# The indices of a token gather: one load and copies on the chip, or a small load for each group of batches

## The chip, the core and the metric

The kernel runs on one core of a Trainium2 chip. A core has five engines with an instruction stream each: TensorE (PE in the rows; its weight loads are PEld), VectorE (DVE), ScalarE (ACT), GpSimd (POOL) and SyncE (SP), which here only issues DMAs. Engines wait for each other and for DMAs through semaphores. The metric is the device time of one execution in microseconds (us).

## The reference, cut to what matters

One layer of a language model is computed for 64 sequences of 256 tokens. The change touches the first step only: each token looks up 32 real and 32 imaginary features in two tables, these are projected to 256 columns, turned by a position phase, and the first 32 frequencies of each sequence are taken.

```python
real = freq_real_w[tokens]                     # tokens: 64 x 256, features: 32 + 32
imag = freq_imag_w[tokens]
...
x = freq_feat @ fte_w + fte_b
x = x * jnp.cos(pp) + jnp.roll(x, 1, axis=-1) * jnp.sin(pp)
residual = x
...
x_ft = jnp.fft.rfft(xb, axis=2, norm='ortho')  # the first 32 modes are used
```

What follows (mixing of the modes, an MLP, a delta-rule attention scan and a quantised layer) isn't touched.

## The kernel before

The program is a sequence of blocks with barriers between them. The first is `embed_and_transform`; it takes the span from 0 to about 205 us. It goes through the 64 batches (sequences) one by one, in 16 groups of four. `FLY = 4` batches have buffers at once, so batch b uses slot b modulo 4. Group 0 is batches 0 to 3. All order is written by hand, in one loop for each engine:

- GpSimd: for a group it copies the group's 128x8 indices from `ids`, which holds all of them in SBUF, to a half of `id_slot` (`copy_ids`, L264) and waits for that copy. Then for each batch it waits until TensorE has transposed batch b-4, which frees the slot (`rows_turned`), and issues two indirect DMAs of 128 rows each (`gather`, L273).
- TensorE: in its turn k it transposes the gathered rows of batch k (`turn_rows`, L445), projects batch k-1 (`project`, L453) and transforms batch k-2 (`transform`, L463). The order within a turn is fixed, so the projection of batch b stands behind the transposition of batch b+1.
- ScalarE copies the transposed rows (L404) and the modes (L409) out of PSUM.
- VectorE: `place` makes `by_cos`, `by_sin` and their sum `x` of a batch (L330 to L338), which raises `placed`.
- SyncE: at the head of each group it loads a sixteenth of the mixing matrices (`afno`, 512 KB, L242). Then for each batch it waits for `placed` and stores `x` as `residual` (L238).

Until batch 31, VectorE, ScalarE and TensorE also do pieces of a one-time preparation of later weights between batches (`prepare`). The two indirect DMAs of a batch raise `gathered[slot]`, on which TensorE's transposition waits:

```python
pool.wait_ge(rows_turned, done(b - FLY))     # gather(b), GpSimd
pool.sem_inc(gather_gate, 1)
for c in range(TH):                          # TH = 2
    pool.indirect_dma_start(rows[:, slot, c], None, d["table"], ...)
```

Of the kernel before, what the change touches and what calls it, by code (L numbers as in the profile page):

```python
# [10 lines left out]
INT32 = mybir.dt.int32  # L11
# [4 lines left out]
P = 128  # L16
SLOTS = 2
# [7 lines left out]
def done(n):  # L25

    return n + 1 + HEAD_START


def stored_to(n):  # L30

    return 16 * (n + 1)
# [112 lines left out]
def embed_and_transform(nc, d, dims, modes_sb, afno_sb, halves):  # L145
# [3 lines left out]
    B, T, D, M = dims["B"], dims["T"], dims["D"], dims["M"]  # L149
    TH, H2, F = T // P, D // P, 2 * M  # L150

    FLY = 4
# [6 lines left out]
    CHUNKS = H2 * (M // MODES_AT_ONCE) // (B // FLY)  # L159
    with ExitStack() as ctx:  # L160
        s = Scope(nc, ctx, "emb")
        ids = s.sb("ids", [P, B * TH], INT32)
        ident = s.sb("ident", [P, P])
        dft = s.sb("dft", [P, TH, 3 * M])
        pos = s.sb("pos", [P, TH, D])
# [8 lines left out]
        id_slot = s.sb("id_slot", [P, SLOTS, FLY * TH], INT32)  # L174
# [4 lines left out]
        x = s.sb("x", [P, FLY, TH, D])  # L179
# [5 lines left out]
        loaded = s.sem("loaded")  # L185
# [7 lines left out]
        soft_exp, soft_in, soft_ln = s.sem("soft_exp"), s.sem("soft_in"), s.sem("soft_ln")  # L193
        sin_in, sin_done = s.sem("sin_in"), s.sem("sin_done")
        weights_ready = s.sem("weights_ready")
        ids_copied = s.sem("ids_copied")
        gather_gate, turn_gate = s.sem("gather_gate"), s.sem("turn_gate")
        gathered = s.sems("gathered", FLY)
        rows_turned = s.sem("rows_turned")
        rows_copied = s.sem("rows_copied")  # L200
# [6 lines left out]
        matrices_loaded = s.sem("matrices_loaded")  # L207

        with nc.Block() as block:

            @block.sync
            def _(sp):
                sp.dma_start(ids[:], d["ids"]).then_inc(loaded, 16)
                sp.dma_start(ident[:], d["ident"]).then_inc(loaded, 16)
                sp.dma_start(dft[:], d["dft"].rearrange("(c p) m -> p c m", p=P)).then_inc(loaded, 16)
                sp.dma_start(pos[:], d["pos"][0:T, :].rearrange("(c p) n -> p c n", p=P)).then_inc(loaded, 16)
                sp.dma_start(fte_a[:], d["fte_w"]).then_inc(loaded, 16)
                sp.dma_start(fte_b[0:M, :], d["fte_w"][M:F, :]).then_inc(loaded, 16)
                sp.dma_start(fte_b[M:F, :], d["fte_w"][0:M, :]).then_inc(loaded, 16)
                sp.wait_ge(padded, 1)  # L220
                sp.dma_start(weights[F:F + 1, :], d["fte_bias"].rearrange("(a n) -> a n", a=1)).then_inc(loaded, 16)
                for h in range(2):
                    part = slice(h * M, (h + 1) * M)
                    sp.dma_start(col[part, 0:1], d["mode_weights"].rearrange("(n a) -> n a", a=1)).then_inc(loaded, 16)
                    sp.dma_start(col[part, 1:2], d["phase"].rearrange("(n a) -> n a", a=1)).then_inc(loaded, 16)
                for slot in range(FLY):
                    sp.sem_inc(stored[slot], 16)
                sp.dma_start(cols[:], d["cols"]).then_inc(weights_loaded, 16)
                sp.dma_start(w1_whole, d["w1"].rearrange("(c p) n -> p c n", p=P)).then_inc(weights_loaded, 16)
                sp.dma_start(wp_whole[:, 0:4 * H2 * D].rearrange("p (k c n) -> p k c n", k=4, c=H2),  # L230
                             d["wp"].rearrange("k (c p) n -> p k c n", p=P)).then_inc(weights_loaded, 16)
                sp.dma_start(wp_whole[:, 4 * H2 * D:NW].rearrange("p (c n) -> p c n", c=H2),
                             d["wab"].rearrange("(c p) n -> p c n", p=P)).then_inc(weights_loaded, 16)

                def store(b, slot):

                    sp.wait_ge(placed, done(b))
                    sp.dma_start(d["residual"][bass.ds(b, 1)].rearrange("a p c n -> p (a c) n"), x[:, slot])\  # L238
                        .then_inc(stored[slot], 16)

                with sp.Fori(0, B // FLY) as i:
                    sp.dma_start(afno_sb[:, bass.ds(i * CHUNKS, CHUNKS)],  # L242
                                 d["afno"][bass.ds(i * CHUNKS, CHUNKS)].rearrange("c p g r n -> p c g r n"))\
                        .then_inc(matrices_loaded, 16)
                    for slot in range(FLY):
                        store(i * FLY + slot, slot)
                sp.wait_ge(matrices_loaded, 16 * (B // FLY))
                for slot in range(FLY):
                    sp.wait_ge(stored[slot], stored_to(B // FLY))

            @block.gpsimd
            def _(pool):
                nc.gpsimd.memset(rows_t[F:P], 0.0).then_inc(ones_set, 1)
                pool.wait_ge(ones_set, 1)
                nc.gpsimd.memset(rows_t[F:F + 1], 1.0).then_inc(ones_set, 1)
                pool.wait_ge(ones_set, 2)
                nc.gpsimd.memset(halves.ones[:], 1.0).then_inc(ones_set, 1)
                pool.wait_ge(loaded, 12 * 16)
                pool.wait_ge(ones_set, 3)

                def copy_ids(i, half):

                    pool.wait_ge(rows_turned, done((i - 1) * FLY - 1))
                    nc.gpsimd.tensor_copy(id_slot[:, half], ids[:, bass.ds(i * (FLY * TH), FLY * TH)]).then_inc(ids_copied, 1)  # L264
                    pool.wait_ge(ids_copied, i + 1)

                def gather(b, half, slot):

                    pool.wait_ge(rows_turned, done(b - FLY))
                    pool.sem_inc(gather_gate, 1)  # L270
                    for c in range(TH):
                        n = slot * TH + c
                        pool.indirect_dma_start(rows[:, slot, c], None, d["table"],  # L273
                                                bass.IndirectOffsetOnAxis(id_slot[:, half, n:n + 1], axis=0))\
                            .then_inc(gathered[slot], 16)

                with pool.Fori(0, B // FLY // SLOTS) as k:
                    for half in range(SLOTS):
                        copy_ids(k * SLOTS + half, half)
                        for slot in range(FLY):  # L280
                            gather((k * SLOTS + half) * FLY + slot, half, slot)

            @block.vector
            def _(dve):
# [1 line left out]
                dve.sem_inc(placed, HEAD_START)  # L286
                dve.sem_inc(products, HEAD_START)
                nc.vector.memset(weights[F:P], 0.0).then_inc(padded, 1)
                dve.wait_ge(loaded, 12 * 16)

                step(nc.vector.tensor_scalar(col[:, 2:3], col[:, 0:1], -1.0, None, ALU.mult))
                step(nc.vector.tensor_tensor(col[:, 3:4], col[:, 0:1], col[:, 2:3], ALU.min))
# [138 lines left out]
            def _(pe):  # L431
                pe.sem_inc(rows_turned, HEAD_START)
                pe.sem_inc(projected, HEAD_START)
                pe.sem_inc(transformed, HEAD_START)
                pe.wait_ge(loaded, 12 * 16)
                pe.wait_ge(ones_set, 3)
                pe.wait_ge(weights_ready, 1)

# [1551 lines left out]
def layout(inputs):  # L1990

    x = np.asarray(inputs["x"])
    B, T = x.shape
# [12 lines left out]
    afno = np.zeros((H2, M, 2, per, bs, per, bs), np.float32)  # L2006
    for part, w in enumerate((tok["afno_wr"], tok["afno_wi"])):
# [3 lines left out]
    G = MODES_AT_ONCE  # L2011
    afno = afno.reshape(H2 * M // G, G, 2, P, P).transpose(0, 3, 1, 2, 4)
    out = {
        "ids": np.ascontiguousarray(x.astype(np.int32).reshape(B * (T // P), P).T),
        "ident": np.eye(P, dtype=np.float32),
        "dft": dft.astype(np.float32),
        "idft": np.concatenate([idft, idft], 0).astype(np.float32),
# [56 lines left out]
def program(nc, d, dims):  # L2074
    B, D, M = dims["B"], dims["D"], dims["M"]
    d = dict(d)
    for name, shape in scratch_shapes(dims).items():
        d[name] = nc.dram_tensor(f"scratch_{name}", shape, FP32).ap()
    with ExitStack() as ctx:
        mixed_sb = Scope(nc, ctx, "mixed").sb("modes", [P, D // P, B, 2, M])  # L2080
        halves = Halves(Scope(nc, ctx, "halves"), mixed_sb, dims)
        with ExitStack() as inner:
            first = Scope(nc, inner, "first")
            modes_sb = first.sb("modes", [P, D // P, 3 * M, B])
            afno_sb = first.sb("afno", [P, (D // P) * (M // MODES_AT_ONCE), MODES_AT_ONCE, 2, P])
            embed_and_transform(nc, d, dims, modes_sb, afno_sb, halves)
            mix_modes(nc, dims, modes_sb, afno_sb, mixed_sb)
        layers(nc, d, dims, mixed_sb, halves)
    with ExitStack() as ctx:
        late = Scope(nc, ctx, "late")  # L2090
        kept, qs = late.sb("kept", [P, 2048]), late.sb("qs", [P, 4])
        delta_scan(nc, d, dims, kept, qs)
        finish(nc, d, dims, Constants(kept, dims), qs)
# [14 lines left out]
```

## Time and profile before

| | us |
|---|---|
| Median of 3 runs | 3897.47 (3895.95 to 3898.99) |
| The profiled execution, its own time | 3899.39 |
| Its span, from the first instruction to the last | 3897.6 |
| GpSimd: first gather starts, last gather starts | 9.27, 193.35 |
| SyncE: the last store of `residual` is issued | 202.85 to 203.19 |
| TensorE: the next block's first matmul | 206.15 |

The mean granted clock of TensorE over the span is 0.977 of full speed. The first block is about a twentieth of the span. It is read best from the timeline, where each engine's instructions stand with the time they started (counted from the span's start), how long they took, the idle time just before, and what ended it. A row of issues is marked SPq; an x4 there joins four.

### The profile page before, as it was taken

How to read it: one execution, taken by the hardware profiler on the slowest of the kernel's cores; microseconds unless marked ns; L12 is line 12 of the kernel's file. 1: busy time of each engine (PE TensorE's matmuls, PEld its weight loads, DVE VectorE, ACT ScalarE, POOL GpSimd, SP SyncE). 2: the span in 40 equal slices, each digit the busy share in tenths (PEclk: the TensorE clock that was granted, in tenths of full speed). 3: DMA queues.
4: the chain of work that ended last, by engine and by line, in shares of the span. 5: the costliest groups of instructions: out<-in, count | busy, mean ns of one | idle time of the engine just before them, and what ended most of it. 6: DMA issues, size and time to landing. Idle time of an engine off the chain costs nothing. (4 is left out here: it accounts for less than half of the span.)

```text
span 3897.6 us, 62334 instructions
## 1 busy us (share of the span) xinstructions
PE 3583.1 (92%) x15631; PEld 2275.7 (58%) x15631; DVE 3267.2 (84%) x4490; ACT 2107.4 (54%) x4287; POOL 2425.0 (62%) x2914
## 2 busy tenths in 40 slices
PE   6868999999999999669999999999999999999698
PEld 5655565555556556335555555555555555566587
DVE  7745777777677677679999999999999999999598
ACT  3215666666666666544454554454545545545474
POOL 6713433433333333168888888888888888877474
PEclk9989999999999999879999999999999999999899
DMA  5511334333333333430011110111101111100795
GB/s 159 158 47 44 83 66 82 83 66 79 85 66 78 87 66 75 85 112 24 24 46 32 33 38 24 46 32 33 42 19 46 32 43 32 22 18 0 235 306 172
DMA packets 647540, 275.08 MB, mean 71 GB/s; under 512 B 544929, under 2 KB 585634, under 8 KB 647458
## 3 DMA queue, kind: packets, MB, share of 16 engines
q1 hardware_dynamic: 620162, 251.37, 24.9%
q10 hardware_dynamic: 23200, 18.61, 1.9%
q0 software_dynamic: 4096, 4.20, 0.6%
q8 instruction: 27, 0.44, 0.0%
q14 instruction: 55, 0.45, 0.0%
HBM read 137.80 MB, written 136.31 MB: 70 GB/s over the span
## 5 line engine op out<-in xcount | busy, mean ns | idle before, releaser
L1481 ACT ACTIVATE scan_S<-scan_S,scan_alpha 128x256 f32<-128x256 f32 x2048 | 790.1, 448 | 849.1 <-DVE scan_Sq L1564 540.4
L1354 POOL TENSOR_TENSOR scan_uk<-scan_u,scan_qk 128x512 f32<-128x512 f32 x1024 | 1106.1, 1101 | 78.9 <-POOL scan_u L1344 69.5
L1711 PE MATMUL scan_S<-scan_uk,scan_ident 128*128 128x512 f32 x2048 | 1027.4, 617 | 53.8 <-ACT scan_S L1481 32.5
L1723 PEld LDWEIGHTS scan_p_o<-scan_Sq,scan_ident 128*128 128x128 f32 x4096 | 780.1, 190 | 323.6 <-issue 243.4
L1723 PE MATMUL scan_p_o<-scan_Sq,scan_ident 128*128 128x256 f32 x4096 | 969.0, 380 | 0.0
L1554 DVE TENSOR_TENSOR scan_Sk<-scan_S,scan_qk 128x1024 f32<-128x1024 f32 x512 | 626.2, 1223 | 34.3 <-PE scan_S L1711 33.5
L1558 DVE TENSOR_REDUCE scan_r<-scan_Sk 128x64 f32<-128x1024 f32 x512 | 626.8, 1224 | 17.6
L1564 DVE TENSOR_TENSOR scan_Sq<-scan_S,scan_qk 128x1024 f32<-128x1024 f32 x512 | 620.9, 1213 | 2.0 <-PE scan_S L1711 1.9
L1711 PEld LDWEIGHTS scan_S<-scan_uk,scan_ident 128*128 128x128 f32 x2048 | 344.7, 189 | 474.1 <-POOL scan_uk L1354 361.8
L1034 PE MATMUL lay_p_y<-lay_w,lay_hid 128*128 128x256 f32 x2048 | 457.2, 381 | 33.1 <-ACT lay_hid L949 31.3
L1034 PEld LDWEIGHTS lay_p_y<-lay_w,lay_hid 128*128 128x128 f32 x2048 | 384.1, 190 | 98.4 <-issue 48.7
L717 POOL TENSOR_TENSOR lay_x<-lay_x,lay_rows 128x1024 f32<-128x1024 f32 x32 | 75.4, 2356 | 552.7 <-DVE lay_x L812 552.7
L1017 PE MATMUL lay_p_h<-lay_x2t,halves_w 128*128 128x512 f16 x1536 | 340.0, 381 | 2.4 <-ACT lay_hid L949 2.4
L1344 POOL TENSOR_TENSOR scan_u<-scan_v,scan_r 128x64 f32<-128x64 f32 x512 | 179.1, 350 | 197.1 <-DVE scan_r L1558 187.8
L832 DVE SCALAR_TENSOR_TENSOR lay_taps<-lay_pre,halves_cols,lay_taps 128x512 f32<-128x512 f32 x384 | 288.5, 751 | 13.6
L949 ACT ACTIVATE lay_hid<-lay_p_h,halves_bias_up,halves_scale_cols 128x512 f32<-128x512 f32 x256 | 198.9, 778 | 155.6 <-PE lay_p_h L1017 155.6
L1017 PEld LDWEIGHTS lay_p_h<-lay_x2t,halves_w 128*128 128x128 f16 x1536 | 148.1, 98 | 189.8 <-issue 14.1
L1075 PE MATMUL lay_p_y<-lay_xnt,halves_wp 128*128 128x512 f16 (+1 forms) x960 | 221.7, 380 | 0.0
L1075 PE MATMUL lay_p_inv<-lay_xnt,halves_wp 128*128 128x512 f16 x768 | 178.7, 383 | 2.0 <-ACT lay_xnt L901 2.0
L886 ACT ACTIVATE lay_x<-lay_x,lay_shift,lay_rstd 128x256 f32<-128x256 f32 x256 | 132.2, 587 | 71.6 <-POOL lay_shift L700 71.6
L1075 PEld LDWEIGHTS lay_p_y<-lay_xnt,halves_wp 128*128 128x128 f16 (+1 forms) x960 | 88.6, 98 | 125.9 <-issue 14.4
L273 POOL DMA_INDIRECT emb_rows<-in_table,emb_id_slot x128 | 129.6, 1012 | 50.9 <-issue 30.8
(220 smaller groups left out, 4390.7 us busy)
## 6 DMA issues: line engine op xcount, KB each, us to landing
scratch_qkv<-lay_conv_out SPq DMA_DIRECT2D x378, 128.0 KB, 3.4
scan_qk<-scratch_qkv SPq DMA_DIRECT2D x128, 256.0 KB, 2.8
scratch_residual<-emb_x SPq DMA_DIRECT2D x64, 256.0 KB, 2.1
lay_res<-scratch_residual ACTq DMA_DIRECT2D x32, 512.0 KB, 4.3
scratch_hidden<-lay_h_out SPq DMA_DIRECT2D x32, 512.0 KB, 3.7
scratch_gate<-lay_gate SPq DMA_DIRECT2D x32, 512.0 KB, 4.6
scan_v<-scratch_qkv SPq DMA_DIRECT2D x64, 256.0 KB, 3.6
fin_o<-scratch_o SPq DMA_DIRECT2D x64, 256.0 KB, 4.6
```

The costliest lines, as they stand in the source:

```text
L832: ins = nc.vector.scalar_tensor_tensor(out=out, in0=src, scalar=w, in1=taps[:, (k - 1) % 2], op0=ALU.mult, op1=ALU.add)
L949: nc.scalar.activation(hid[:, k], p_h[k % 2][:, :], ACT.Gelu, bias=bias_up[:, k:k + 1], scale=up_scale)\
L1017: last = nc.tensor.matmul(p_h[k % 2][:, :], w1[:, of_w, c, k * P:(k + 1) * P], x2t[:, c, of_x], start=(c + m == 0), stop=(c == H2 - 1 and ...
L1034: last = nc.tensor.matmul(p_y[j // 2][:, (j % 2) * D:(j % 2 + 1) * D], hid[:, k, j * P:(j + 1) * P], w2[:, k], start=(k == 0), stop=(k == ...
L1075: last = nc.tensor.matmul(out, wp[:, of_w, at:at + width], xnt[:, c, of_x], start=(c + m == 0), stop=(c == H2 - 1 and m == 2))
L1354: nc.gpsimd.tensor_tensor(uk[x][:, gs], us, over_d(1, slot, at, t), ALU.mult).then_inc(uk_ready[x], 1)
L1481: last = nc.scalar.activation(S[x][:, g], S[x][:, g], ACT.Copy, scale=alpha[:, x * GC + g, bass.ds(n, 1)])
L1554: nc.vector.tensor_tensor(Sk[:], S[x][:], over_d(1, slot, groups(x), t), ALU.mult).then_inc(prod[x], 1)
L1558: nc.vector.tensor_reduce(r[x][:], Sk[:].rearrange("p g e d -> p g d e"), AX.X, ALU.add).then_inc(red[x], 1)
L1564: nc.vector.tensor_tensor(Sq[:, pair_slot, :, half_of_pair, groups(x)].rearrange("p e g d -> p g e d"), S[x][:], over_d(0, slot, groups(x) ...
L1711: last = nc.tensor.matmul(S[x][:, bank * 2:bank * 2 + 2].rearrange("p g e d -> p (g e d)"), ident[:], uk[x][:, bank * 2:bank * 2 + 2].rear ...
L1723: last = nc.tensor.matmul(p_o[slot][:, 0:2 * G * DH], ident[:], Sq[:, slot, e].rearrange("p t g d -> p (t g d)"), start=(e == 0), stop=(e ...
```

## The change

`ids` goes. SyncE loads the 128x8 indices of groups 0 and 1 from DRAM straight into the two halves of `id_slot` at the start. In its loop, which is now written for two groups at a time, it loads the indices of group i+2 into the half that group i used, behind the four stores of group i. The table of indices in DRAM has two groups of padding, so that the last two loads have something to read. GpSimd waits at the head of a group for its load (`ids_loaded[half]`) and copies nothing. At the block's end SyncE also waits for the last index loads.

```diff
-        ids = s.sb("ids", [P, B * TH], INT32)
...
-                sp.dma_start(ids[:], d["ids"]).then_inc(loaded, 16)
+                for half in range(SLOTS):
+                    sp.dma_start(id_slot[:, half], d["ids"][:, half * FLY * TH:(half + 1) * FLY * TH]).then_inc(ids_loaded[half], 16)
...
+                def load_ids(i, half):
+
+                    sp.wait_ge(rows_turned, done((i - 1) * FLY - 1))
+                    sp.sem_inc(index_gate, 1)
+                    sp.dma_start(id_slot[:, half], d["ids"][:, bass.ds(i * (FLY * TH), FLY * TH)]).then_inc(ids_loaded[half], 16)
+
+                with sp.Fori(0, B // FLY // SLOTS) as k:
+                    for half in range(SLOTS):
+                        i = k * SLOTS + half
+                        sp.dma_start(afno_sb[:, bass.ds(i * CHUNKS, CHUNKS)],
+                                     d["afno"][bass.ds(i * CHUNKS, CHUNKS)].rearrange("c p g r n -> p c g r n"))\
+                            .then_inc(matrices_loaded, 16)
+                        for slot in range(FLY):
+                            store(i * FLY + slot, slot)
+                        load_ids(i + SLOTS, half)
...
+                for half in range(SLOTS):
+                    sp.wait_ge(ids_loaded[half], stored_to(B // FLY // SLOTS))
...
-                def copy_ids(i, half):
-
-                    pool.wait_ge(rows_turned, done((i - 1) * FLY - 1))
-                    nc.gpsimd.tensor_copy(id_slot[:, half], ids[:, bass.ds(i * (FLY * TH), FLY * TH)]).then_inc(ids_copied, 1)
-                    pool.wait_ge(ids_copied, i + 1)
...
-                        copy_ids(k * SLOTS + half, half)
+                        pool.wait_ge(ids_loaded[half], k * 16 + 16)
+                        pool.sem_inc(gather_gate, 1)
...
-        "ids": np.ascontiguousarray(x.astype(np.int32).reshape(B * (T // P), P).T),
+        "ids": np.pad(x.astype(np.int32).reshape(B * (T // P), P).T, ((0, 0), (0, 2 * 4 * (T // P)))),
```

Since `loaded` has one load less, three engines wait for 11 loads instead of 12.

SyncE's stream at the end of a group, before: the fourth store, then the loop's end; the next instruction that issues anything is the load of `afno` at the loop's head.

```order
30 L238 ISA [waits emb_placed]
31 L238 DMA scratch_residual<-emb_x 128x512
32 L241 REGISTER_ALU
33 L241 COMPARE_AND_BRANCH
34 L209 UNCONDITIONAL_BRANCH [waits emb_stored2,emb_stored1,emb_stored3,emb_stored0,emb_matrices_loaded]
```

The same place in the changed program, at the end of the first of the two groups in its loop.

```order
31 L238 ISA [waits emb_placed]
32 L238 DMA scratch_residual<-emb_x 128x512
33 L243 ISA
34 L245 ISA [waits emb_rows_turned]
35 L245 DMA emb_id_slot<-in_ids 128x8
36 L250 ISA
37 L250 DMA first_afno<-in_afno 128x1024
```

The index load stands behind the fourth store, and so behind that store's wait for `placed`, and ahead of the next load of the matrices.

GpSimd's stream at the head of the second group of its loop, before.

```order
25 L273 DMA emb_rows<-in_table,emb_id_slot 128x64
26 L264 ISA [waits emb_rows_turned]
27 L264 COPY emb_id_slot<-emb_ids 128x8
28 L265 REGISTER_ALU
29 L269 ISA [waits emb_ids_copied]
30 L273 DMA emb_rows<-in_table,emb_id_slot 128x64 [waits emb_rows_turned]
```

The same place in the changed program.

```order
22 L278 DMA emb_rows<-in_table,emb_id_slot 128x64
23 L274 ISA [waits emb_ids_loaded1]
24 L278 DMA emb_rows<-in_table,emb_id_slot 128x64 [waits emb_rows_turned]
```

The copy, its wait and a register instruction are gone; a wait for the load's semaphore stands in their place. The streams of TensorE, VectorE and ScalarE are the same as before.

## Rows read from the trace of the kernel before

**Rows 1.** Windows: busy time of each engine, TensorE's clock, DMA share, two stretches.

```profile
core 0: us, PE busy (x) PEld busy (x) DVE busy (x) ACT busy (x) POOL busy (x), PEclk, DMA share, GB/s
9.30:89.30 80.00, 60.04 (x372) 50.63 (x373) 65.96 (x135) 25.23 (x58) 58.38 (x63) 0.96 0.53 164
89.30:194.30 105.00, 87.69 (x518) 71.89 (x517) 79.48 (x150) 32.30 (x77) 76.73 (x80) 0.93 0.53 160
```

**Rows 2.** Groups of GpSimd's instructions, 9 to 200 us: busy us, mean ns, idle before.

```profile
L273 POOL DMA_INDIRECT emb_rows<-in_table,emb_id_slot x128 | 129.6, 1012 | 50.9 <-issue 30.8 <-PE emb_p_rows L445 11.1 <-POOL emb_id_slot L264 9.0
L264 POOL COPY emb_id_slot<-emb_ids 128x8 int32 x15 | 5.6, 373 | 0.1
```

**Rows 3.** Timeline of GpSimd: start us, us, instruction, idle before and its releaser.

```profile
21.00 0.96 POOL L273 DMA_INDIRECT emb_rows<-in_table,emb_id_slot  x1 [1.12 <-PE emb_p_rows L445]
...
32.34 0.97 POOL L273 DMA_INDIRECT emb_rows<-in_table,emb_id_slot  x1 [0.90 <-POOL emb_id_slot L264]
...
66.50 1.21 POOL L273 DMA_INDIRECT emb_rows<-in_table,emb_id_slot  x1 [0.90 <-PE emb_p_rows L445]
...
99.48 1.43 POOL L264 COPY emb_id_slot<-emb_ids 128x8 int32 x1
101.80 0.96 POOL L273 DMA_INDIRECT emb_rows<-in_table,emb_id_slot  x1 [0.90 <-POOL emb_id_slot L264]
...
114.85 0.96 POOL L273 DMA_INDIRECT emb_rows<-in_table,emb_id_slot  x1 [0.90 <-POOL emb_id_slot L264]
...
170.97 0.96 POOL L273 DMA_INDIRECT emb_rows<-in_table,emb_id_slot  x1 [0.90 <-POOL emb_id_slot L264]
...
183.73 1.32 POOL L273 DMA_INDIRECT emb_rows<-in_table,emb_id_slot  x1 [0.90 <-PE emb_p_rows L445]
185.35 0.94 POOL L273 DMA_INDIRECT emb_rows<-in_table,emb_id_slot  x1 [0.30 <-issue]
```

**Rows 4.** Timeline of SyncE's issues; x4 joins a group's stores, first start to last end.

```profile
0.74 0.41 SPq L213 DMA_DIRECT2D emb_ids<-in_ids  x1
1.20 0.42 SPq L214 DMA_DIRECT2D emb_ident<-in_ident  x1
...
25.19 6.72 SPq L238 DMA_DIRECT2D scratch_residual<-emb_x  x4
...
71.69 8.74 SPq L238 DMA_DIRECT2D scratch_residual<-emb_x  x4
...
103.02 6.85 SPq L238 DMA_DIRECT2D scratch_residual<-emb_x  x4
110.32 0.36 SPq L242 DMA_DIRECT2D first_afno<-in_afno  x1
...
170.20 11.49 SPq L238 DMA_DIRECT2D scratch_residual<-emb_x  x4
...
184.38 7.84 SPq L238 DMA_DIRECT2D scratch_residual<-emb_x  x4
```

**Rows 5.** Timeline of TensorE and VectorE, batch 60's transposition and batch 59's way out.

```profile
188.22 0.38 PE L445 MATMUL emb_p_rows<-emb_ident,emb_rows 128*64 128x128 f32 x2
...
188.44 1.03 PE L453 MATMUL emb_p_x<-emb_weights,emb_rows_t 128*128 128x256 f32 x4
...
191.02 0.69 DVE L338 TENSOR_TENSOR emb_x<-emb_by_cos,emb_by_sin 128x512 f32<-128x512 f32 x1
```

**Rows 6.** Waits, 9 to 206 us: who waited for whom, us in total, times, longest.

```profile
PE emb_p_rows L445 <- DVE emb_weights L320: 19.6, 1, 19.6
...
PE emb_p_rows L445 <- DMA emb_rows<-in_table,emb_id_slot: 12.5, 15, 1.9
```

**Rows 7.** DMA issues up to 260 us: KB each, median us from issue to landing.

```profile
scratch_residual<-emb_x SPq DMA_DIRECT2D x64, 256.0 KB, 2.1
...
halves_cols<-in_cols SPq DMA_DIRECT2D x1, 22.0 KB, 1.7
```

**Rows 8.** Windows: group 14's stretch, columns as in Rows 1.

```profile
171.00:183.70 12.70, 10.54 (x50) 8.94 (x49) 7.16 (x16) 3.17 (x8) 7.86 (x9) 0.73 0.42 133
```

More of the change, by code:

```diff
@@ L195, in embed_and_transform @@
         weights_ready = s.sem("weights_ready")
-        ids_copied = s.sem("ids_copied")
-        gather_gate, turn_gate = s.sem("gather_gate"), s.sem("turn_gate")
+        ids_loaded = s.sems("ids_loaded")
+        gather_gate, turn_gate, index_gate = s.sem("gather_gate"), s.sem("turn_gate"), s.sem("index_gate")
         gathered = s.sems("gathered", FLY)
@@ L239, in store @@
                         .then_inc(stored[slot], 16)
[L241 to L246, printed above, removed]
+                def load_ids(i, half):
[11 more added lines that the diff above has]
+                        load_ids(i + SLOTS, half)
                 sp.wait_ge(matrices_loaded, 16 * (B // FLY))
+                for half in range(SLOTS):
+                    sp.wait_ge(ids_loaded[half], stored_to(B // FLY // SLOTS))
                 for slot in range(FLY):
@@ L257, in _ @@
                 nc.gpsimd.memset(halves.ones[:], 1.0).then_inc(ones_set, 1)
-                pool.wait_ge(loaded, 12 * 16)
+                pool.wait_ge(loaded, 11 * 16)
                 pool.wait_ge(ones_set, 3)
-                def copy_ids(i, half):
-                    pool.wait_ge(rows_turned, done((i - 1) * FLY - 1))
-                    nc.gpsimd.tensor_copy(id_slot[:, half], ids[:, bass.ds(i * (FLY * TH), FLY * TH)]).then_inc(ids_copied, 1)
-                    pool.wait_ge(ids_copied, i + 1)
                 def gather(b, half, slot):
@@ L288, in _ @@
                 nc.vector.memset(weights[F:P], 0.0).then_inc(padded, 1)
-                dve.wait_ge(loaded, 12 * 16)
+                dve.wait_ge(loaded, 11 * 16)
                 step(nc.vector.tensor_scalar(col[:, 2:3], col[:, 0:1], -1.0, None, ALU.mult))
@@ L434, in _ @@
                 pe.sem_inc(transformed, HEAD_START)
-                pe.wait_ge(loaded, 12 * 16)
+                pe.wait_ge(loaded, 11 * 16)
                 pe.wait_ge(ones_set, 3)
```

## The prediction

> **What bounds the kernel now.** I read the windows of the first block first, then GpSimd's groups and its timeline, then SyncE's, and last the waits.
>
> Between the first and the last gather no engine is full: from 9.3 to 89.3 us VectorE is busy 66.0 of 80 us, TensorE 60.0, GpSimd 58.4; from 89.3 to 194.3 us GpSimd 76.7 of 105 [rows 1]. The busy share hides that GpSimd never rests. Its 128 indirect DMAs take 129.6 us, 15 copies inside the stretch 5.6, and the idle time before the DMAs adds up to 50.9 [rows 2]. The timeline shows what that idle time is: 0.30 us before each DMA that follows another, as at 185.35, and 0.90 after each copy, as at 101.80 and 114.85 [rows 3]. Both come whether or not anything is awaited, so they are GpSimd's own way from one instruction to the next. A group is thus 8 x 0.945 + 7 x 0.30 + 0.20 + 0.90, about 10.8 us, and with the DMAs' spread (129.6 - 128 x 0.945 = 8.6 us in all, 0.55 a group) near 11.4. Group 9 starts at 114.85 and group 15 at 183.73 [rows 3]: 68.9 us for six, 11.48 each. GpSimd sets the pace of the late half. TensorE agrees: it waited 15 times, 12.5 us in all, for gathered rows [rows 6].
>
> In the early half the preparation of weights slows the others, and GpSimd runs ahead. What shows it is the time from a group's first gather to the issue end of the last store of the group before it. I call it the pair, since it is what the change hangs on. Group 5 starts at 66.50, and group 4's stores end at 71.69 + 8.74 = 80.43: a pair of 13.9 us. Group 8 starts at 101.80, and group 7's stores end at 103.02 + 6.85 = 109.87: 8.1 us [rows 3, 4]. These are the longest and the shortest of 15. Of the seven late ones (groups 8 to 14 stored) the median is 8.6 and the mean 9.0, among them 183.73 to 192.22 (8.5) and 170.97 to 181.69 (10.7) [rows 3, 4].
>
> **What goes.** Between two groups GpSimd had 0.20 + 0.90 us instead of 0.30: 0.80 x 15 = 12.0 us. The copies took longer than their 0.20 in places (1.43 at 99.48 [rows 3]): 5.6 - 15 x 0.20 = 2.6 us more. If GpSimd stayed the only limit, the block would be 14.6 us shorter. Bounds: 0 to -14.6.
>
> **What comes.** The index load of group i+2 stands behind SyncE's wait for the fourth store of group i. The half of `id_slot` is free much sooner, but the load isn't issued sooner. Its way into the gather has three pieces. SyncE goes from the store's end to the next issue in 0.45 us with a loop's end between (109.87 to 110.32 [rows 4]); without it I take 0.25. For the landing, a 22 KB load took 1.7 us and a 256 KB store 2.1 [rows 7]; the index load is 4 KB, behind a store in the same queue. Twelve times the size costs 0.4 there, so a fifth of 22 KB may save 0.3 at most: bounds 1.4 and 2.1, and I take 1.7, the row of the nearer size. GpSimd's first DMA after a wait has 0.90 us after the copy [rows 3], and I take 0.85. Together 2.8 us, with bounds 2.5 and 3.3.
>
> The Trainium skill (DMA: Bandwidth & Descriptors, Anatomy of one DMA) gives a transfer a fixed part of about 2.0 us however small, mostly completion, fitted on GpSimd's path. By it each group would start 0.3 us later than by the row, 14 x 0.3 = 4 us on the sum below, still within 0.2%. The rows lie on both sides of it (1.7 and 2.1).
>
> So group i+2 starts no sooner than pair + 2.8 after group i+1: 8.1 + 2.8 = 10.9 us at the shortest pair, 11.4 at the median, 11.8 at the mean. GpSimd alone would need 8 x 0.945 + 8 x 0.30 + 0.55 = 10.5. A new loop takes the place of the old one: gather, landing, transposition of the next group's first batch, projection of the last batch, `x`, store, index load, gather. One turn of it is seen at the end: two DMAs of batch 60 run from 183.73 to 186.29, its rows are transposed at 188.22, batch 59 is projected at 188.44 and its `x` done at 191.71, and its store is issued by 192.22 [rows 3 to 5]. There is little waiting to squeeze out: 1.9 us to the transposition, 3.5 to `x`, 0.5 to the store.
>
> **The sum**, against the profiled execution's own 3899.4 us:
> - Start: SyncE issues one load more, 0.46 us (1.20 - 0.74 [rows 4]). TensorE's first transposition waits for the weights, which VectorE makes after the last of these loads (19.6 us of wait [rows 6]), so it comes 0.46 later. GpSimd's group 1 waits for that transposition with or without a copy (21.00, released by TensorE [rows 3]). The cost goes on into the next term.
> - Groups 2 to 8: group 0's stores end at 31.91 [rows 4], now 32.4; group 2 starts at 35.2 instead of 32.34 [rows 3], 2.9 us late. TensorE and VectorE have a backlog there (pairs up to 13.9), which takes up part of it; what reaches group 9 is between 0 and 2.9. I take +1.0, nearer to zero, since the backlog is longer than the delay.
> - Groups 9 to 15: six periods. For the new one I take a pair of 8.4, between the shortest and the median, because the long pairs fall where TensorE ran at half clock for a time (mean share 0.73 in group 14's stretch [rows 8]). 8.4 + 2.8 = 11.2 against 11.48: 6 x -0.28 = -1.7. Bounds 6 x (10.9 - 11.48) = -3.5 and 6 x (11.8 - 11.48) = +1.9.
> - End: SyncE waits for the last index load besides the last store, which is issued 0.6 us after the store's start and lands at about the same latency: +0.5 on the barrier that TensorE waits at.
>
> Sum -0.2, so 3899.2, and as this execution lay 1.9 over the median of the runs, 3897. A gain of 14.6 us on GpSimd is thus forecast to vanish into a wait for the index load. Faster or slower by over 0.2% (7.8 us) is what a measurement here can tell from no change.
>
> **The rivals.**
> - *The load comes in time*, 0.14: GpSimd stays the limit and the whole 14.6 us is gained, less 1 for the ends: 3884. It needs pair + 2.8 below 10.5, so a pair below 7.7. For it: the long pairs contain late landings that the shifted loads of the matrices may spare. Against: the shortest of 15 is 8.1.
> - *VectorE or TensorE paces the block anyway*, 0.13: both run well loaded in the early half (66.0 and 60.0 of 80 us [rows 1]). Then neither the copy nor the wait counts in groups 1 to 8, and only six or seven boundaries gain 11.48 - 10.5 = 1.0 each, -6, if the load is early there: 3892. This too is within 0.2%.
> - *Slower: TensorE's half clock gets onto the path*, 0.12. In the old order GpSimd ran ahead by up to four batches and hid a dip; in the new loop each pair is on the path. If every second group had group 14's pair of 10.7 and the rest 8.6, the mean period would be 9.65 + 2.8 = 12.45, against 11.6 over groups 1 to 15 ((183.73 - 21.00) / 14 [rows 3]): 14 x 0.85 = +12, 3909. It decides from a mean pair of 9.4 on.
>
> **How the numbers follow.** Forecast 0.61, the three rivals 0.14, 0.13 and 0.12. Faster by over 0.2%: the first rival and a little of the second, 0.15. Slower: 0.12. Within: 0.73. The forecast's own range is 3897 with -3.5, -1.0, +1.9, +1.9 and the landing's 14 x 0.4 both ways, not all at once: 3892 to 3903. Reaching out to the first and third rival until a tenth is left on each side: 3888 to 3905.
>
> **What the profile after would show.** No copies; GpSimd's idle time before a group's first gather up from 0.9 to between 1 and 2 us and released by the DMA into `id_slot`; 0.30 us before all others. Group 2 starts near 35.2. Each group from 9 on starts pair + 2.8 after the one before, at 11.0 to 11.5 us. The next block's first matmul comes at 203 to 209 us instead of 206.15. The prediction is wrong if the idle time at a group's head is 0.3 us (the load was in time: first rival), or if the pairs have grown past 9.4 (third), or if the load lands much later than 1.7 us after its issue, which would cost 14 us for each us.

## The result and the profile after

The changed kernel takes 3910.2 us in the median of 7 runs (3906.0 to 3916.5), the kernel before 3897.5 in 7 runs of its own (3893.8 to 3901.8). The ratio is 1.0035, 95% interval 1.0025 to 1.0045: slower by 13 us, where no change was forecast. The profiled execution is the slowest of the seven, at 3916.5 us with a span of 3914.6; against it the profile before has 3899.4 and 3897.6, so 17 us are to be found in the trace, where the medians differ by 13.

All of them lie in the first block. The windows of the kernel after, from the first gather to the end of the block's work, and from there to the end of the span:

```profile
9.30:220.70 211.40, 158.78 (x931) 132.44 (x931) 152.12 (x297) 60.74 (x139) 129.98 (x128) 0.93 0.49 149
220.70:3914.00 3693.30, 3425.13 (x14700) 2146.70 (x14700) 3114.51 (x4187) 2043.37 (x4147) 2285.49 (x2763) 0.98 0.26 66
```

The same two stretches of the kernel before; the second is as long as after the change, within 0.2 us.

```profile
9.30:203.90 194.60, 154.46 (x931) 128.02 (x931) 151.63 (x297) 59.42 (x138) 135.10 (x143) 0.95 0.52 161
203.90:3897.00 3693.10, 3428.61 (x14700) 2147.68 (x14700) 3114.53 (x4187) 2045.85 (x4147) 2287.40 (x2763) 0.98 0.26 66
```

GpSimd's timeline after the change, at the heads of groups 2, 4, 9, 11 and 15 (compare [rows 3]):

```profile
30.44 0.94 POOL L278 DMA_INDIRECT emb_rows<-in_table,emb_id_slot  x1 [0.30 <-issue]
37.03 0.94 POOL L278 DMA_INDIRECT emb_rows<-in_table,emb_id_slot  x1 [5.64 <-PE emb_p_rows L451]
...
62.48 0.94 POOL L278 DMA_INDIRECT emb_rows<-in_table,emb_id_slot  x1 [2.70 <-DMA emb_id_slot<-in_ids]
...
127.07 0.94 POOL L278 DMA_INDIRECT emb_rows<-in_table,emb_id_slot  x1 [0.42 <-issue]
...
150.58 1.32 POOL L278 DMA_INDIRECT emb_rows<-in_table,emb_id_slot  x1 [1.91 <-DMA emb_id_slot<-in_ids]
...
200.76 0.94 POOL L278 DMA_INDIRECT emb_rows<-in_table,emb_id_slot  x1 [1.80 <-DMA emb_id_slot<-in_ids]
```

The copies are gone, and in their place stands a wait at the head of each group from 2 on: 1.8 to 5.6 us at 11 of the 14, 0.4 to 1.4 at groups 8, 9 and 10. Its releaser is the index load. (Where the row names TensorE, as at 37.03, the transposition it names was long done; the load had landed 0.97 us before, as it had at 127.07, where the row names nothing.) SyncE's timeline shows where that load stands:

```profile
25.75 6.71 SPq L238 DMA_DIRECT2D scratch_residual<-emb_x  x4
32.81 0.35 SPq L245 DMA_DIRECT2D emb_id_slot<-in_ids  x1
...
49.52 9.44 SPq L238 DMA_DIRECT2D scratch_residual<-emb_x  x4
59.31 0.35 SPq L245 DMA_DIRECT2D emb_id_slot<-in_ids  x1
...
137.59 9.52 SPq L238 DMA_DIRECT2D scratch_residual<-emb_x  x4
147.49 0.35 SPq L245 DMA_DIRECT2D emb_id_slot<-in_ids  x1
```

Group 2's stores end at 49.52 + 9.44 = 58.96, the load for group 4 is issued at 59.31, and the group's first gather starts at 62.48. For group 11 the three times are 147.11, 147.49 and 150.58. From the store's end to the gather it is 3.5 us both times; over the 14 groups it is 3.1 to 4.6, on the mean 3.55.

The waits of the block after the change; gathered rows kept TensorE waiting for 12.5 us before [rows 6].

```profile
PE emb_p_rows L451 <- DMA emb_rows<-in_table,emb_id_slot: 27.2, 20, 3.6
POOL emb_rows L278 <- DMA emb_id_slot<-in_ids: 24.5, 11, 4.1
```

Group 9 starts 12.2 us later than before (127.07 against 114.85 [rows 3]), group 15 17.0 later (200.76 against 183.73). The next block's first matmul comes at 223.52 instead of 206.15, 17.4 later. That is the whole difference of the two profiled executions.

### The profile page after: what moved, and what is told of

Read it like the earlier page. It is cut to its first block and busy times, and to the rows that moved or that the text cites. A ratio compares the mean times of both kernels' runs of the same rounds, so it can differ in the third digit from the quotient of the medians.

```text
span 3914.6 us, 62376 instructions
## 1 busy us (share of the span) xinstructions
PE 3583.9 (92%) x15631; PEld 2279.1 (58%) x15631; DVE 3267.6 (83%) x4490; ACT 2105.8 (54%) x4287; POOL 2417.7 (62%) x2898
```

## The experiments

Theory W: the loss is GpSimd's wait for an index load that stands behind SyncE's wait for the fourth store. Rival Q: the 16 small loads hold up other DMAs. Rival C: TensorE's half clock. Each kernel was timed against the kernel before on the same chip (its median there 3896 to 3899 us).

**Four places for indices (e1_four_deep).** The load behind group i's stores is for group i+4; two more loads come at the start, behind the others.

```diff
-        id_slot = s.sb("id_slot", [P, SLOTS, FLY * TH], INT32)
+        DEEP = 4
+        id_slot = s.sb("id_slot", [P, DEEP, FLY * TH], INT32)
...
-                        load_ids(i + SLOTS, half)
+                        load_ids(i + DEEP, half)
```

> The changed kernel with four places for indices instead of two, so that the load behind the stores of group i is for group i+4. Theory W (the whole loss is GpSimd's wait for the index load, which stands behind the fourth store): the load has some 20 us more, no wait is left, GpSimd sets the pace without copies, 10.5 us a group; 3884 us, and the idle time at a group's head is 0.3 us. Rival Q (the 16 small loads in SyncE's queue, and the matrices' load behind them, hold up the gathers or the stores): the loads are all still there, 3905 to 3910. Rival C (TensorE's half clock, whatever GpSimd does): between, 3890 to 3900, with as many stretches at half clock as after the change.

Measured: 3886.5 us, ratio 0.9973 (0.9961 to 0.9985). GpSimd's groups and the head of group 9:

```profile
L281 POOL DMA_INDIRECT emb_rows<-in_table,emb_id_slot x128 | 132.4, 1034 | 53.3 <-issue 38.4 <-PE emb_p_rows L454 14.9
```

```profile
113.29 2.95 POOL L281 DMA_INDIRECT emb_rows<-in_table,emb_id_slot  x1 [0.30 <-issue]
```

No idle time is put down to the index load any more. At the head of 12 of the 15 groups after the first stands 0.30 us, as between any two gathers; at groups 1, 4 and 5 GpSimd waits 1.2 to 1.9 us for TensorE. All 16 loads are still there, in the same place. Taking away the wait turned 13 us of loss into 10 of gain.

**The load ahead of the fourth store (e2_ahead_of_store).** Two places, one line moved.

```diff
-                        for slot in range(FLY):
+                        for slot in range(FLY - 1):
                             store(i * FLY + slot, slot)
                         load_ids(i + SLOTS, half)
+                        store(i * FLY + FLY - 1, FLY - 1)
```

> The changed kernel with the index load one place earlier, ahead of the fourth store of the group instead of behind it; two places as before. Theory W: the load is issued about 2 us earlier, so a group can start about 2 us sooner: 8.4 - 2.0 + 3.5 = 9.9 us after the one before, less than GpSimd's own 10.5 in the late half; 3884 to 3892, a wait is left in the early half alone. Rival Q: nothing changes, 3905 to 3910.

Measured: 3892.2 us, ratio 0.9989 (0.9980 to 0.9998), at the upper end of what W expected. The wait isn't gone everywhere: group 2 has 3.42 us before its first gather, groups 4, 6 and 9 have 1.3 to 1.9, those after 9 have 0.3 to 0.6. Moving the load past one wait of SyncE is worth 18 us.

**Loads that nobody waits for (e3_spare_loads).** The kernel before with the same 16 loads, into a spare tile.

```diff
+                def load_spare(i, half):
+                    sp.wait_ge(rows_turned, done((i - 1) * FLY - 1))
+                    sp.sem_inc(index_gate, 1)
+                    sp.dma_start(spare[:, half], d["ids"][:, bass.ds(i * (FLY * TH), FLY * TH)]).then_inc(spare_loaded[half], 16)
...
+                        sp.wait_ge(spare_loaded[half], k * 16 + 16)
+                        load_spare(i + SLOTS, half)
```

> The kernel before, copies and all, with the 16 index loads added in the changed kernel's place on SyncE, into a tile that nobody reads. Theory W: loads without a wait cost nothing but the last one's landing, 3897 to 3899. Rival Q: the loads alone slow the block, 3905 to 3910.

Measured: 3898.3 us, ratio 1.0004 (0.9995 to 1.0014). The loads alone cost nothing that shows. With e1 this ends rival Q.

**No copies and no loads (e4_unrolled).** GpSimd's loop is written out, and each gather reads its column of `ids`.

```diff
-                with pool.Fori(0, B // FLY // SLOTS) as k:
-                    for half in range(SLOTS):
-                        copy_ids(k * SLOTS + half, half)
-                        for slot in range(FLY):
-                            gather((k * SLOTS + half) * FLY + slot, half, slot)
+                for b in range(B):
+                    gather(b, b % FLY)
```

> The kernel before without copies and without index loads: GpSimd's loop is written out, 64 batches, so that each gather reads its indices straight from the one tile that holds all of them. Theory W and the sum of the prediction: the copies' 14.6 us come back, less what VectorE and TensorE need in the early half: 3884 to 3888. If the copies were hidden by other engines: 3894 to 3898. If a longer instruction stream costs GpSimd time, it shows as idle time between gathers over 0.30 us.

Measured: 3885.9 us, ratio 0.9975 (0.9965 to 0.9986). GpSimd's timeline at the head of group 15:

```profile
171.40 0.94 POOL L267 DMA_INDIRECT emb_rows<-in_table,emb_ids  x1 [0.30 <-issue]
172.64 0.94 POOL L267 DMA_INDIRECT emb_rows<-in_table,emb_ids  x1 [0.30 <-PE emb_p_rows L436]
```

Group 15 starts at 172.6 instead of 183.7, 11.1 us sooner, and the longer program shows no gaps over 0.31 from 75 us on. The copies' 14.6 us give back 10.5 by the medians when nothing takes their place. (The profiled execution, at 3885.5, is 13.9 below that of the kernel before, but only 11.1 of it lie in the first block.) The rest is seen before 75 us, where five gathers have 0.7 to 1.5 us of waiting for TensorE ahead of them instead of 0.30. So the term of what goes was right in kind and about a quarter too large, and e1 and e4 beat both kernels.

**The load behind the matrices (e5_behind_matrices).** The load of the matrices moves from the loop's head to a place ahead of the index load; the first one stands ahead of the loop.

```diff
+                load_matrices(0)
...
-                        sp.dma_start(afno_sb[:, bass.ds(i * CHUNKS, CHUNKS)],
-                                     d["afno"][bass.ds(i * CHUNKS, CHUNKS)].rearrange("c p g r n -> p c g r n"))\
-                            .then_inc(matrices_loaded, 16)
                         for slot in range(FLY):
                             store(i * FLY + slot, slot)
+                        load_matrices(i + 1)
                         load_ids(i + SLOTS, half)
```

> The changed kernel with the index load behind the next 512 KB load of the matrices instead of ahead of it. Theory W says that each us by which the indices land later costs about 14 us. If the small load waits in the queue for the matrices, which land some 4 us after their issue, it lands about 0.5 + 2 us later than now: 14 x 2.5 = 35, so 3945. If it passes them, only the later issue counts, 14 x 0.5 = 7: 3917. Rival Q (the loads themselves, not the wait): 3910, as after the change.

Measured: 3937.9 us, ratio 1.0103 (1.0088 to 1.0119). SyncE's issues and the group they are for:

```profile
149.00 0.36 SPq L248 DMA_DIRECT2D first_afno<-in_afno  x1
149.70 0.35 SPq L245 DMA_DIRECT2D emb_id_slot<-in_ids  x1
```

```profile
154.45 0.94 POOL L289 DMA_INDIRECT emb_rows<-in_table,emb_id_slot  x1 [4.01 <-PE emb_p_rows L462]
```

From the load's issue to the gather it is now 4.75 us instead of 3.1. The small load lands just behind the large one that is ahead of it in its queue: here the matrices at 153.30 and the indices at 153.48, and in all 15 such pairs 0.2 to 1.5 us apart in this order. With the later issue a group starts some 2.2 us later after the fourth `x` than in the changed kernel, 14 x 2.2 = 31, and 27.6 were measured.

**The same wait, no store ahead (e7_same_wait_no_store_ahead).**

```diff
-                        for slot in range(FLY):
+                        for slot in range(FLY - 1):
                             store(i * FLY + slot, slot)
+                        sp.wait_ge(placed, done(i * FLY + FLY - 1))
                         load_ids(i + SLOTS, half)
+                        store(i * FLY + FLY - 1, FLY - 1)
```

> The changed kernel with the index load between SyncE's wait for the fourth x of the group and the store of it: the same wait, but the load is issued some 0.6 us earlier and has no store just ahead of it in the queue. If the store ahead is what made the landing 2.15 us instead of the 1.7 that I took, each group gains 0.6 + 0.4 us: 14 x 1.0, so 3896. If only the earlier issue counts: 14 x 0.6 = 8, so 3902. If neither: 3910.

Measured: 3904.8 us, ratio 1.0021 (1.0012 to 1.0030). A load's issue and the gather it lets go:

```profile
140.11 0.35 SPq L245 DMA_DIRECT2D emb_id_slot<-in_ids  x1
```

```profile
142.87 0.94 POOL L280 DMA_INDIRECT emb_rows<-in_table,emb_id_slot  x1 [1.96 <-DMA emb_id_slot<-in_ids]
```

That is 2.76 us instead of 3.1. The last of a load's 16 semaphore increments comes 1.72 us after its issue (median of the 16 loads) against 2.16 in the changed kernel: the store ahead in the queue goes with 0.44 more. (Four of the changed kernel's 16 loads land in 1.72 to 1.84 in spite of it.) The way into the gather is shorter by 1.0 us a group as the first branch had it, but the time fell by 5.4 us and not by 14. The profiled execution, one of its slowest, shows where it went. Group 9 starts at 118.7 instead of 127.1, a gain of 1.0 a group (with the clock at 0.95 from 21 to 130 us instead of 0.87). In the late half the time from a group's first gather to the fourth `x` grew by as much as the way behind it shrank (9.2 us against 8.1). The windows of that time for groups 11 to 14, the third number from the end being the granted share of TensorE's clock:

```profile
142.87:152.28 9.41, 6.83 (x35) 5.66 (x34) 5.45 (x12) 2.02 (x6) 7.28 (x8) 0.82 0.56 162
155.27:162.99 7.72, 6.60 (x42) 5.42 (x42) 6.08 (x13) 2.31 (x6) 5.89 (x7) 1.00 0.58 188
165.96:175.86 9.90, 7.37 (x39) 6.16 (x38) 5.61 (x13) 2.38 (x6) 7.73 (x8) 0.83 0.50 157
178.97:189.79 10.82, 6.76 (x35) 5.64 (x34) 5.43 (x11) 2.02 (x6) 6.92 (x7) 0.84 0.41 131
```

Groups 9, 11, 13 and 14 take 9.4 to 10.8 us, and in each TensorE had half clock (1.2 GHz) for 3.4 us; groups 10, 12 and 15, at full clock, take 7.7 to 8.6. After the change group 12 alone of the late ones has such a stretch. So the long times come together with the lower clock. (Group 14 is long without it too: 9.3 after the change, at full clock.) Whether it is their cause was not tried.

**TensorE kept busy (e6b_busy_tensor).**

```diff
+                    pe.wait_ge(rows_copied, done(b - 2))
+                    if slot == 0:
+                        for _ in range(8):
+                            nc.tensor.matmul(p_rows[0][:, 0:P], ident[:], ident[:], start=True, stop=True)
                     pe.wait_ge(gathered[slot], (b - slot) * (16 * TH // FLY) + 16 * TH)
-                    pe.wait_ge(rows_copied, done(b - 2))
```

> The changed kernel with eight matmuls of no use (128x128, 1.2 us at full clock) ahead of TensorE's wait for the first rows of each group, so that it doesn't rest there; the output is the same. Theory C (an important part of the early half's loss is TensorE's half clock, which follows such rests): fewer stretches at half clock before 130 us than the 27 us after the change, and 3900 to 3905. Theory W alone: the clock's part is small, the matmuls hide in the wait or cost up to 1.2 us a group: 3910 to 3925.

Measured: 3919.9 us, ratio 1.0065 (1.0052 to 1.0079). Windows from 21 to 130 us, of the changed kernel:

```profile
21.00:130.00 109.00, 89.70 (x507) 75.83 (x507) 83.32 (x151) 32.38 (x73) 68.10 (x67) 0.87 0.46 138
```

And of this one:

```profile
21.00:130.00 109.00, 94.58 (x644) 83.72 (x644) 81.92 (x149) 32.23 (x71) 64.84 (x66) 0.97 0.46 136
```

The granted share of the clock rose from 0.87 to 0.97 (6.8 us at 1.2 GHz instead of 27.3), and as much was done in that time as before (VectorE x149 against x151, GpSimd x66 against x67). But the matmuls of no use were not as small as expected. A group's eight take 2.0 us at full clock, not 1.2:

```profile
42.25 2.03 PE L450 MATMUL emb_p_rows<-emb_ident 128*128 128x128 f32 x16
```

That is 16 x 2.0 = 32 us. Much of it is hidden, since TensorE's waits for gathered rows fell from 27.2 to 3.0 us, and the time rose by 9.7. Group 1 alone starts 3.2 us later (24.78 against 21.55). From there to group 9 this kernel takes 103.8 us against 105.5 after the change, and from 9 to 15, with 3.4 us of half clock in both, 77.6 against 73.7. If the matmuls cost each early group what they cost a late one, (77.6 - 73.7) / 6 = 0.65 us, the early half would have taken 110.7 at the old clock. By this estimate, from one execution of each kernel, the higher clock gave back some 7 us. So e6b doesn't end rival C: the lower clock can be part of the early half's loss, and how large a part stays open.

**The preparation behind the last batch (e8_prepare_last).** Two executions.

```diff
-                turns(dve, [(place, 0)], B, FLY, head=32, between=prepare)
+                turns(dve, [(place, 0)], B, FLY, head=32)
+                for k in range(32):
+                    prepare(k)
```

and so on ScalarE and TensorE.

> The changed kernel with the preparation of the later weights, which lies between the batches up to batch 31, moved behind the last batch on VectorE, ScalarE and TensorE. The total is of no interest (some 20 us come at the end, 3915 to 3930); what counts is when group 9 starts, 127.07 after the change. If the preparation lies on the new loop's path in the early half, the periods of groups 2 to 8 fall from 13.2 to the 12.1 of the late half and group 9 starts near 120 or sooner. If the early half was long for another reason (the index loads land later there, TensorE's clock), it stays at 125 to 128.

Measured: 3928.2 us. Groups 2, 9 and 15 start:

```profile
35.75 0.94 POOL L278 DMA_INDIRECT emb_rows<-in_table,emb_id_slot  x1 [4.18 <-DMA emb_id_slot<-in_ids]
...
120.84 0.94 POOL L278 DMA_INDIRECT emb_rows<-in_table,emb_id_slot  x1 [1.88 <-DMA emb_id_slot<-in_ids]
...
195.05 0.94 POOL L278 DMA_INDIRECT emb_rows<-in_table,emb_id_slot  x1 [1.68 <-DMA emb_id_slot<-in_ids]
```

Group 9 starts at 120.8 instead of 127.1. From group 2 to 9 a period is (120.84 - 35.75) / 7 = 12.2 us, and from 9 to 15 (195.05 - 120.84) / 6 = 12.4: without the preparation the two halves are alike, and 6.2 us of the early loss are gone. The preparation isn't the only thing that changed there, though. The clock rose as well, from 0.87 to 0.94:

```profile
21.00:130.00 109.00, 85.52 (x506) 71.60 (x505) 73.56 (x145) 28.45 (x73) 69.64 (x72) 0.94 0.48 145
```

So the 6.2 us belong to the preparation on the new loop's path and to the clock together.

## Why the prediction was wrong

**Right: the mechanism.** The copies were on GpSimd's path, and most of their 14.6 us comes back when nothing takes their place (e4: 10.5 by medians, 11.1 in the first block's trace). In the changed kernel a wait for the index load takes their place (e1 removes the wait and keeps the loads; e2 and e7 shorten it, e5 lengthens it, and the time follows; e3 has the loads and no wait). The loop was named in the prediction, with its place on SyncE.

**Wrong in size: "Together 2.8 us", the way from the store's end to the gather.** It is 3.5. SyncE takes 0.36 and not 0.25, the landing 2.16 and not 1.7, GpSimd 0.97 and not 0.85. The largest piece is the landing. I took the row of a 22 KB load, though the text itself said that a store stands ahead in the queue; with none ahead the load does land in 1.72 (e7). 0.7 us in each of 14 groups is 9.8 us, which alone puts the forecast at 3907, past its range. (Eight of these ways lie ahead of group 9, so some 5.6 of the 9.8 us are also in the next term.)

The Trainium skill (DMA: Bandwidth & Descriptors, Anatomy of one DMA) with its fixed 2.0 us, fitted on GpSimd's path, lay nearer to 2.16 than my 1.7, though on the other side of the 1.72 that the load takes with no store just ahead. The same page (Queues, rings and completion order) says that an SDMA engine takes a queue's descriptors in order; e5 and e7 agree with it, 3.1 us from issue to gather becoming 4.75 behind the matrices and 2.76 without the store.

**Wrong: "I take +1.0, nearer to zero, since the backlog is longer than the delay".** What reached group 9 is 12.2 us: 0.5 from the later start of group 1, the rest from eight periods of 13.2 us, each a pair and a way, in place of 11.73. Group 2 alone started at 37.03 and not near 35.2, since its load landed 3.25 us after its issue, later than any other of the 16. The step took the pairs of up to 13.9 us in the early half for slack that would be used up. They were slack for GpSimd alone. The backlog is VectorE's, ScalarE's and TensorE's preparation of weights; before, GpSimd worked ahead of it for up to four batches and it cost little. In the new loop the fourth `x` releases the next gathers, so whatever delays that `x` delays the loop. That the backlog did not take up the wait is shown by e1: with the loads kept and the wait gone, group 9 starts at 113.29 instead of 127.07. What makes the early pairs long (9.7 us on the mean, against 8.7 in the late half) is shown in part. With the preparation moved and the clock higher, 6.2 of the 12.2 us go (e8); how they divide between the two stays open. The other 6.0 (120.84 - 114.85) are 0.7 for the start of group 1 and eight periods of 12.4 against the old one's 11.73.

**Groups 9 to 15:** forecast -1.7, measured (200.76 - 127.07) - 68.88 = +4.8. The period is 12.28 instead of 11.2: 0.8 from the way, which is 3.6 on the mean of these six, and 0.3 from pairs of 8.7 on the mean where I took 8.4.

**The end:** forecast +0.5; from group 15's first gather to the next block it is 22.76 us against 22.42, so +0.3. The terms measured, 12.2 + 4.8 + 0.3 = 17.3, make the difference of the profiled executions, 17.1.

**The rivals.** The first, that the load comes in time, is what the change would have been with the load two groups further ahead (e1), and in good part with it one place earlier (e2). The second fails: in the early half both the copies and the wait counted, since group 9 starts at 107.8 without either (e4) and at 127.1 with the wait, against 114.85. The third had the time nearly right (3909), in part by luck: its pairs of 9.65 are too long (9.2 on the mean of all 15, so below the 9.4 from which it was to decide) and its way of 2.8 too short. Its cause, the half clock on the path, is neither shown nor ruled out as a part of the loss: the changed kernel has 27.3 us of it before 130 us against 10.2 before the change, but e6b and e8 changed the clock together with something else. What doesn't hang on it is that the wait is the cause: e1 has 17.1 us of half clock before 130 us, more than the kernel before the change, and is 10 us faster than it. What was not tried: a run in which only the clock differs.

## What to carry to other kernels

"Two groups ahead" is counted from where the load is issued, not from when its buffer is free. Before a load takes the place of a copy, find the last wait ahead of it on the engine that issues it, and follow the loop from there back to itself: issue, landing behind whatever is ahead in the same queue, hand-over, and the work that raises the semaphore. A backlog on one engine is slack for another only as long as the one doesn't wait for the other; a new wait can turn it into path.

## What the runs showed of the hardware that I had not expected

The same 4 KB load took 1.72 us from issue to its last semaphore increment, 2.16 with a 256 KB store issued just ahead in the queue, and 3.8 with a 512 KB load ahead (medians of 16 in e7, the changed kernel and e5; four of the 16 behind a store took no more than 1.84). GpSimd's first indirect DMA started 0.97 us after the load's landing in each of the 14 groups of the changed kernel, and a following one 0.30 us after the one before. And eight matmuls of no use a group raised the granted clock from 0.87 to 0.97 over 109 us and still made the kernel 9.7 us slower (e6b), since at 2.0 us a group they weren't all hidden.
